# The residual of three sums enters PSUM as an identity product; statistics and norm read the sum there

### What is the reference?

```python
x = x + mamba(layernorm(x))                      # L0: scan over 64 positions, 16 states, out_proj
x = x + cross_attention_16x64(layernorm(x), ctx) # L0
x = x + moe_top2_of_8(layernorm(x))              # L0, F = 256
x = x + rope_self_attention_16x8(layernorm(x))   # L1, @ Wproj + bproj
x = x + cross_attention_16x8(layernorm(x), ctx)  # L1, @ Wo + bo
x = x + moe_top2_of_8(layernorm(x))              # L1, F = 512
```

### What was edited?

In `gate_y` and `out1` TensorE first multiplies the identity by the residual, which opens the accumulation in the PSUM bank; the block's own product is added onto it. VectorE's additions `mix` and `out1` are gone. `bn_stats` and the normalization read the PSUM bank (`SUMMED_BANK`), and a new step `keep` copies the sum to SBUF between the statistics and the normalization. The interleaving (`TURNS`) of all four engines and the useless products (`WARM`: 31 before, 30 after) are also changed; of these tables only a part is shown.

```diff
+SUMMED_BANK = {1: 2, 4: 0, 5: 0}
...
 def layer_norm(t, l):
-    return [(name, t, l) for name in ("stats", "spread_of", "norm")]
+    return [(name, t, l) for name in ("stats", "spread_of", "keep", "norm")]
...
-    steps += [("mix", t)] + layer_norm(t, 1)
+    steps += layer_norm(t, 1)
...
     "tensor": (
-        3, 1, 1, 3, 3, 1, 1, 2, 2, 2, 4, 1, 6, 1, 4, 5, 2, 1, 2, 1, 4, 3, 1, 1, 3, 1, 1, 3,
+        3, 1, 1, 3, 3, 1, 1, 2, 2, 1, 1, 1, 3, 1, 6, 1, 4, 5, 2, 1, 2, 1, 4, 3, 1, 1, 3, 1,
...
     "vector": (
-        6, 1, 14, 1, 2, 1, 4, 1, 1, 10, 2, 1, 4, 5, 4, 1, 4, 1, 1, 3, 1, 3, 1, 1, 4, 2, 1,
+        19, 1, 2, 2, 5, 8, 1, 3, 2, 1, 4, 5, 4, 1, 4, 1, 1, 1, 1, 5, 3, 1, 2, 1, 2, 4, 1, 1,
...
 WARM = {
-    ("norm", 0, 2): 1,
-    ("probs", 0, 0, 0): 5,
-    ("project1", 0): 2,
-    ("spread", 0, 1): 5,
-    ("turn_out", 0, 2): 2,
+    ("gate_y", 0): 4,
+    ("probs", 0, 0, 0): 6,
+    ("queries0", 0, 0): 1,
+    ("scores0", 0, 0): 1,
+    ("spread", 0, 1): 6,
+    ("turn_out", 0, 2): 1,
     ("up", 0, 1, 0): 2,
-    ("context", 1, 0): 2,
-    ("keys0", 1, 0): 4,
-    ("norm", 1, 1): 2,
+    ("context", 1, 0): 1,
+    ("keys0", 1, 1): 1,
+    ("out1", 1, 1): 1,
+    ("probs", 1, 0, 1): 1,
     ("up", 1, 0, 0): 2,
     ("up", 1, 1, 0): 2,
-    ("values1", 1, 1, 0): 1,
     ("values1", 1, 2, 0): 1,
 }
...
             def gate_y(t):
                 pe.wait_ge(loaded["shape"], 16)
+                pe.wait_ge(scan_done[t], STEPS)
+                mm(at(t, 2, D), ident, x_in[:, t, :], True, False)
                 pe.wait_ge(yg_ready[t], 1)
                 for c in range(NC):
-                    ins = mm(at(t, 2, D), y_sum[:, c, cols(t)], w_out[:, c, :], c == 0, c == NC - 1)
+                    ins = mm(at(t, 2, D), y_sum[:, c, cols(t)], w_out[:, c, :], False, c == NC - 1)
                 ins.then_inc(mamba_done[t], 1)
...
             def out1(t, k):
+                pe.wait_ge(biased[t], k + 1)
+                mm(at(t, 0, D), ident, x_res[:, t, :], True, False)
                 pe.wait_ge(o1T_ready[t], k)
-                mm(at(t, 0, D), O1T[:, cols(t)], w[("w_p1", "w_px")[k - 1]]).then_inc(attn_done[t], 1)
+                mm(at(t, 0, D), O1T[:, cols(t)], w[("w_p1", "w_px")[k - 1]], False, True).then_inc(attn_done[t], 1)
...
             def ln_input(t, l):
-                return ((x_in, x_mix)[l] if l < 2 else x_res)[:, t, :]
+                if l in SUMMED_BANK:
+                    return at(t, SUMMED_BANK[l], D)
+                return (x_in if l == 0 else x_res)[:, t, :]
...
                 if l == 1:
-                    after("mix", t)
+                    dve.wait_ge(mamba_done[t], 1)
...
                 elif l > 3:
-                    after("out1", t, l - 3)
+                    dve.wait_ge(attn_done[t], l - 2)
...
+            def keep(t, l):
+                if l in SUMMED_BANK:
+                    dve.tensor_copy((x_mix if l == 1 else x_res)[:, t, :], ln_input(t, l))
...
-            def mix(t):
-                dve.wait_ge(mamba_done[t], 1)
-                mark(dve.tensor_tensor(x_mix[:, t, :], x_in[:, t, :], at(t, 2, D), ALU.add), "mix", t)
...
-            def out1(t, k):
-                dve.wait_ge(attn_done[t], k + 1)
-                dve.wait_ge(biased[t], k + 1)
-                mark(dve.tensor_tensor(x_res[:, t, :], x_res[:, t, :], at(t, 0, D), ALU.add), "out1", t, k)
```

More of the change, by code:

```diff
@@ L208 @@
     "tensor": (
[3 rows of a table removed]
[4 rows of a table added]
     "scalar": (
[3 rows of a table removed]
[3 rows of a table added]
     "gpsimd": (
-        5, 1, 5, 5, 1, 4, 5, 1, 2, 1, 3, 1, 2, 1, 3, 6, 2, 6, 1, 1, 2, 2, 1, 1, 1, 1, 1, 4,
-        2, 3, 2),
+        4, 1, 5, 5, 2, 4, 4, 1, 5, 1, 1, 2, 4, 1, 1, 5, 1, 1, 1, 4, 2, 5, 3, 2, 1, 4, 1, 1,
+        1, 1, 2),
     "vector": (
[4 rows of a table removed]
[4 rows of a table added]
 }
 WARM = {
-    ("norm", 0, 2): 1,
-    ("probs", 0, 0, 0): 5,
-    ("project1", 0): 2,
-    ("spread", 0, 1): 5,
-    ("turn_out", 0, 2): 2,
+    ("gate_y", 0): 4,
[4 more added lines that the diff above has]
+    ("turn_out", 0, 2): 1,
     ("up", 0, 1, 0): 2,
-    ("context", 1, 0): 2,
-    ("keys0", 1, 0): 4,
-    ("norm", 1, 1): 2,
+    ("context", 1, 0): 1,
+    ("keys0", 1, 1): 1,
+    ("out1", 1, 1): 1,
+    ("probs", 1, 0, 1): 1,
     ("up", 1, 0, 0): 2,
     ("up", 1, 1, 0): 2,
-    ("values1", 1, 1, 0): 1,
     ("values1", 1, 2, 0): 1,
@@ L1403, in _ @@
                  "du": du_of, "inflow": inflow, "scan": scan_step, "weigh_last": weigh_last, "masks": masks,
-                 "context": context, "sum_y": sum_y, "gate_y": gate_y, "mix": mix, "stats": stats_of, "spread_of": spread_of, "norm": norm,
+                 "context": context, "sum_y": sum_y, "gate_y": gate_y, "stats": stats_of, "spread_of": spread_of, "keep": keep, "norm": norm,
                  "max0": max0, "shift0": shift0, "sum0": sum0, "weights0": weights0, "scale0": scale0, "out0": out0, "rotate": rotate, "turn": turn,
-                 "widen": widen, "values_1": values_1, "max1": max1, "shift1": shift1, "weights_of": weights_of, "scale_out": scale_out, "out1": out1,
+                 "widen": widen, "values_1": values_1, "max1": max1, "shift1": shift1, "weights_of": weights_of, "scale_out": scale_out,
                  "route": route, "top2": top2, "lead": lead, "places": places, "picks": picks, "pick_gap": pick_gap, "gates": gates,
```

### What did one profiled run look like?

The page is one execution under the profiler, slowest core; times in us unless marked ns, Lnnn a source line. Parts: engine busy times, 40 slices in busy tenths (PEclk is TensorE's granted clock), DMA queues, the critical chain, the costliest instruction groups (busy, mean ns, idle before and its releaser), DMA issues.

```text
span 158.7 us, 3633 instructions; the slowest of 8 cores (157.4 to 158.7 us)
## 1 busy us (share of the span) xinstructions
PE 143.5 (90%) x1384; PEld 116.5 (73%) x1393; DVE 108.5 (68%) x292; ACT 81.7 (51%) x227; POOL 51.4 (32%) x75
## 2 busy tenths in 40 slices
PE   6996899987997996999999999979899899999993
PEld 2474767875673785989996799666478778798993
DVE  2279967998799997449837947566776664376452
ACT  3197699829778780265541293271345343064300
POOL 6201353850797953323832133613000200100000
PEclk9999999999999999999999999999999999999999
DMA  6699999999200000000000000000000000000001
GB/s 97 188 318 331 363 327 308 384 293 349 88 0 0 6 0 0 4 0 0 4 4 2 0 0 4 2 0 4 0 0 4 0 0 2 4 0 0 4 0 33
DMA packets 2339, 12.40 MB, mean 78 GB/s; under 512 B 393, under 2 KB 1042, under 8 KB 1810
## 3 DMA queue, kind: packets, MB, share of 16 engines
q1 hardware_dynamic: 2320, 12.17, 24.1%
q10 hardware_dynamic: 2, 0.00, 0.0%
HBM read 12.04 MB, written 0.13 MB: 77 GB/s over the span
## 4 chain that ended last, share of the span: by engine, by line
PE 48%; issue 23%; DVE 13%; ACT 6%; POOL 4%; DMA 4%; POOLq 0%; SPq 0%; DVEq 0%
PE ps L508 45%; DMA pack_front<-in_w_in 4%; DVE swept L1124 3%; ACT decay L863 2%; DVE ps L1113 2%; PE ps L689 2%; POOL swept L1011 2%; POOL rstd L988 1%; PE ps L522 1%; DVE xn L1093 1%; DVE scores L1278 1%; DVE row_max L1206 1%; DVE row_sum L1215 1%; ACT KT L844 1%; ACT V L848 1%
## 5 line engine op out<-in xcount | busy, mean ns | idle before, releaser
L508 PE MATMUL ps<-xT,pack_moe 128*128 128x128 f32 x256 | 34.3, 279 | 0.0
L508 PEld LDWEIGHTS ps<-xT,pack_moe 128*128 128x128 f32 x256 | 30.9, 192 | 2.5 <-issue 1.8
L863 ACT ACTIVATE decay<-late,pack_mamba 128x126 f32<-128x126 f32 x64 | 20.0, 393 | 3.5 <-DVE late L1167 3.5
L1364 DVE SCALAR_TENSOR_TENSOR x_res<-ps,gate,x_res 128x128 f32<-128x128 f32 x32 | 11.1, 348 | 14.7 <-PE ps L508 14.5
L1011 POOL TENSOR_TENSOR swept<-swept,c_copy 128x512 f32<-128x512 f32 x14 | 18.1, 1296 | 9.4 <-DVE swept L1124 9.3
L1124 DVE TENSOR_TENSOR_SCAN swept<-decay,ps 128x512 f32<-128x512 f32 x16 | 19.4, 1216 | 1.2 <-ACT decay L863 0.7
L988 POOL TENSOR_TENSOR rstd<-mean_var,half 128x1 f32<-128x1 f32 x12 | 6.6, 549 | 40.7 <-DVE mean_var L1089 40.7
L508 PE MATMUL ps<-swept,ident 128*128 128x256 f32 x54 | 14.6, 396 | 1.4 <-POOL swept L1014 1.0
L508 PE MATMUL ps<-pack_moe,swept 128*128 128x128 f32 x96 | 13.8, 280 | 0.8 <-DVE x_res L1364 0.8
L508 PE MATMUL ps<-pack_moe,pack_front 128*128 128x128 f32 x96 | 13.9, 281 | 0.4 <-DVE x_res L1364 0.4
L508 PE MATMUL ps<-warm 128*128 128x512 bf16 x34 | 11.8, 459 | 1.7 <-DVE warm L1374 1.3
(11 more groups left out here) (161 smaller groups left out, 266.1 us busy)
## 6 DMA issues: line engine op xcount, KB each, us to landing
pack_moe<-in_moe SPq DMA_DIRECT2D x1, 4120.0 KB
pack_moe<-in_moe SPq DMA_DIRECT2D x1, 3076.0 KB, 21.8
pack_attn<-in_attn SPq DMA_DIRECT2D x1, 1088.0 KB, 12.1
pack_keys<-in_keys SPq DMA_DIRECT2D x1, 1024.0 KB, 8.5
pack_attn<-in_attn SPq DMA_DIRECT2D x1, 514.0 KB, 23.1
pack_attnx<-in_attnx SPq DMA_DIRECT2D x1, 385.0 KB, 12.7
pack_shape<-in_shape SPq DMA_DIRECT2D x1, 326.0 KB, 9.9
pack_front<-in_w_in SPq DMA_DIRECT2D x1, 260.0 KB, 5.8
```

The source lines that it names most:

```text
L508: return pe.matmul(out_ap, lhsT, rhs, start=start, stop=stop)
L863: ins = act.activation(later(decay[:, s % RING, i, c, :]), later(delta[:, c, cols(t)]), ACT.Exp, scale=a_neg[:, c, n:n + 1])
L1364: dve.scalar_tensor_tensor(x_res[:, t, :], at(t, 3, D), gate[:, t, e:e + 1], x_res[:, t, :], ALU.mult, ALU.add).then_inc(acc_done[t], 1)
```

### How fast was the old version?

| | before |
|---|---|
| time, median of 3 runs | 160.22 us (159.9 to 160.37) |
| the profiled execution's own time | 160.44 us |
| its span, slowest core (core 2) | 158.7 us (cores 157.4 to 158.7) |
| busy: TensorE, weight loads | 143.5 us (90%), 116.5 us (73%) |
| busy: VectorE, ScalarE, GpSimd | 108.5, 81.7, 51.4 us (68%, 51%, 32%) |
| granted TensorE clock | 1.0 in every slice |
| chain of waits, by engine | PE 48%, issue 23%, DVE 13%, ACT 6%, POOL 4%, DMA 4% |

### What happened to the run time?

Run time went down by 1.2%.

| | before | after |
|---|---|---|
| time, median | 160.17 us (4 runs) | 158.24 us (158.19 to 158.25, 4 runs) |
| ratio after to before | | 0.988, 95% interval 0.9863 to 0.9897 |
| the profiled execution's own time | 160.44 us | 158.24 us |
| its span, slowest core | 158.7 us (core 2) | 156.4 us (core 0; cores 155.6 to 156.4) |

A forecast was written before the change was run, and what follows sets the result against it. TensorE was taken as the bound from 66 to 92 us, with the norm's chain latency counting from 60 to 66 us. Terms of -1.0 and +0.5 summed to -0.5 us, giving 159.7 us, range 158.5 to 160.9.

The forecast's parts named there:

- The chain of a norm shortens by about 0.3 us: Ahead of a norm, a 0.29 us VectorE addition goes; the copy replacing it stands in the wait for GpSimd's root.
- Six identity products cost 0.27 us each, two thirds hidden, 0.5 us paid: On TensorE, float32 products ahead of the wait for the block's own operand add 1.6 us; 0.5 us paid in full stretches.
- net 0.5 us gained: Whole kernel: 1.0 us gained on norm chains at three places, less 0.5 us paid for identity products.
- It counts at three places: Where the other stream cannot fill TensorE, the shorter norm chain gains 3 x 0.32 = about 1.0 us.
- The new interleaving moves both terms and cannot be priced from these rows: Changed engine order: given no size of its own; it moves the chain gain and product cost, and widens the range.
- The way to a slower kernel, 161.2 us: TensorE's total limits everywhere, chains already hidden: products cost 1.6 us against some 0.6 gain; slower by over 0.3%: chance 0.20.

### Why was the prediction wrong in size, and what made the kernel faster?

The largest single cause of the 1.93 us is not the new way to sum. About 0.92 us come from the new order and useless products in stream 0's scan, which runs ahead of the first changed sum: with these alone, and the old sums, the kernel took 159.15 us against 160.10. Most of that is one entry. The kernel before ran four useless products ahead of stream 1's keys product, and ScalarE had the copy of those keys in its queue ahead of the next decays of stream 0's scan. It waited 1.20 us for the keys, and the scan waited for the decays. With those four products left out and nothing else changed, the kernel took 159.55 us against 160.12, and the stretch from the first scan step to the first statistics after the scan fell from 23.20 to 22.57 us.

The other half came from the new sums and the new order behind the scan, and only from both together. From the first scan step to VectorE's last instruction the new sums alone gained 0.50 us, the whole new order alone lost 0.30, and the two together gained 1.91. So the sums are worth 0.50 us in the old order and 2.21 in the new one: no single figure is theirs.

Point by point:

- *The chain of a norm shortens by about 0.3 us, because the addition goes and the copy fits into the wait for the root.* Right. With the new sums in the old order, three stretches that end in a changed sum are 0.39, 0.32 and 0.25 us shorter. The copy starts in GpSimd's 0.55 us for the root or just before it.
- *Six identity products cost 0.27 us each, two thirds hidden, 0.5 us paid; net 0.5 us gained.* The net was right for the sums in the old order: they took 159.65 us against 160.10, and from the first scan step to the end 0.50 us less (gains of 1.06 us in some stretches between two norms, losses of 0.56 in others). How the 0.56 splits between products paid in full stretches and chains that wait elsewhere was not separated, so that it matches the 0.5 forecast as paid may be chance.
- *It counts at three places: stream 1 after its Mamba block, each stream after its second attention of layer 1.* One and a bit of three. Stream 0's second attention gave 0.32 us. Stream 1 after its Mamba block gave 0.10, and stream 1's second attention nothing (the stretch up to it is unchanged, the rest to the end 0.05 us longer). In their place came stream 0 after its Mamba block, 0.39 us, of which the next stretch gave back 0.25, and stream 1's first attention, 0.25 us. Stream 0's first attention came 0.19 us sooner, and 0.31 us were lost right behind it. That two wrong places were made good by two others is luck.
- *The new interleaving moves both terms and cannot be priced from these rows; it widens the range.* This is the step that failed. The interleaving is a term of its own, and with the new sums in place it is the largest: the whole change brought 1.91 us from the first scan step to the end; less the 0.50 of the sums, that leaves 1.41 us. The 0.92 us in the scan could have been looked for: the diff deletes the four useless products, and the trace of before shows them for 1.03 us on TensorE right ahead of the keys, with ScalarE idle for 1.20 us until those keys came. The forecast read only the rows near the sums, and set a lower bound, 158.5 us, that left no room for it.
- *The way to a slower kernel, 161.2 us: the products are paid everywhere.* It did not come about; 0.56 us were lost, not 1.6. The stated range ended at 160.9 us and so left out the very case that the forecast named as its strongest rival.

The remaining 0.49 us (1.91 less 0.92 less 0.50) belong to the later order together with the new sums. One piece can be read in the rows. VectorE's last multiplication of stream 1's scan took 0.99 us before, when it started 0.02 us after GpSimd's:

```profile
58.66 0.99 DVE L1101 TENSOR_TENSOR swept<-swept,c_copy 128x256 f32<-128x256 f32 x1
```

```profile
58.64 0.72 POOL L1008 TENSOR_TENSOR swept<-swept,c_copy 128x256 f32<-128x256 f32 x1 [0.76 <-DVE swept L1124]
```

After, another VectorE step is put ahead of it, and it takes 0.43 us:

```profile
57.69 0.43 DVE L1115 TENSOR_TENSOR swept<-swept,c_copy 128x256 f32<-128x256 f32 x1
```

```profile
57.06 0.73 POOL L1016 TENSOR_TENSOR swept<-swept,c_copy 128x256 f32<-128x256 f32 x1 [0.76 <-DVE swept L1138]
```

The difference, 0.56 us, goes with the order and not with the sums. With the new sums in the old order this step still takes 0.99 us, and the stretch from stream 0's statistics after its scan to those after its first attention takes 20.89 us; in the new order it takes 20.33, which is the 0.56 us. With the old sums in the new order the step takes 0.43 us as well. The two stretches behind move by +0.19 and -0.11. No run moved this step alone, so how much of it reaches the end is not shown.

The new sums and the new order do lean on each other in one place, and this was tested. The new order lets GpSimd start its multiplication for stream 1's scan ahead of stream 0's bias addition, that is, beside VectorE's normalization. With the source in PSUM the normalization takes 0.41 us there. With that source alone put back to the copy in SBUF, it took 1.27 us and the kernel 159.04 us, 0.80 more (0.69 between the landmarks). This is one reason why the whole new order with the old sums, at 160.43 us, gained nothing, though its scan was 0.93 us shorter. In the stretch behind the scan it lost 0.93 us by the slow normalization (1.28 us in place of 0.35) and won 0.56 by the multiplication, 0.37 in all. It lost 0.48 us in the stretch behind that one, won 0.13 in the next, and lost 0.51 in layer 1; the causes of these three were not looked for.

The Trainium skill, in "SBUF — State Buffer" under "Who interferes with whom", says that VectorE and GpSimd share one pair of SBUF ports; that a VectorE instruction in a two-port mode, which a `tensor_scalar` can enter, contends for it, and whichever engine is first keeps it to the end of its instruction; and that a VectorE instruction with two SBUF inputs contends with a GpSimd instruction that reads SBUF. By "VectorE: DVE Perf Modes", "Why PSUM operands drop a tier", a source in PSUM rules the two-port modes out. The runs agree: the normalization, a `tensor_scalar`, took 1.27 and 1.28 us from SBUF beside GpSimd and ended 0.08 and 0.09 us after GpSimd's instruction, and took 0.41 us from PSUM beside it; the multiplication, with two SBUF inputs, took 0.99 us when it began right behind GpSimd's and 0.43 when that was nearly done.

### What carries over to other kernels?

Price every part of a diff by its own place in the trace, tables of order and filler included: an edit that comes along with the named one can be worth more than it. Useless products ahead of a real one were not free here, because ScalarE, which feeds the scan, had that product's result next in its queue; read who waits for the next real product, not only whether TensorE was idle. When an operand moves from SBUF to PSUM, look also at what the other engine may now do at the same time.

### What did the runs show of the hardware?

- A normalization of 128x128 float32 on VectorE took 0.35 us from SBUF and 0.41 from PSUM; with a GpSimd multiplication of 1.26 to 1.27 us just begun it took 1.27 us from SBUF and still 0.41 from PSUM.
- A `bn_stats` of 128x128 took 0.29 us from SBUF and 0.30 from PSUM, and the copy of the sum from PSUM to SBUF 0.25 us.
- Leaving out four useless products (1.03 us on TensorE) in a stage where TensorE waited 1.19 us at one place left the granted clock at 1.0.
- A VectorE multiplication of two SBUF tiles of 128x256 float32 took 0.99 us when it began 0.02 us after one of 0.72 us on GpSimd, and 0.43 us when it began 0.10 us before the end of one.
- The program repeats itself closely: between the first scan step and the first statistics the eight cores of the kernel after lie within 0.02 us of each other. The start of the first scan step, which hangs on the first loads, differed by 0.75 us between them, so differences of 0.1 us show between landmarks inside the program and not in the whole time of a few runs.
